# Eight cores, head of an attention and Mamba kernel: the core's own context computed on VectorE instead of loaded, and one weight load moved up

## The chip, the cores and the metric

The kernel runs on all eight cores of one Trainium2 chip. The cores don't talk to each other. The time is the device time of the slowest core in us; the median of several runs counts. TensorE is written PE in the rows, VectorE DVE, ScalarE ACT, GpSimd POOL, and SyncE SP (its queue of DMA issues SPq, that of ScalarE ACTq).

## The reference, cut to what matters

```python
# x: (4, 256, 256), ctx_1024: (4, 256, 128), mask: (4, 256)
x = x + L0_xattn(layernorm(x), ctx_1024, mask, Wq, Wk, Wv, Wo)      # 16 heads, 8 of keys and values, head width 128
x = x + L0_ffn(layernorm(x), ...)                                   # 8 experts, 2 of them per token, and a shared one
x = x + L1_xattn(ctx_1024, layernorm(x), in_proj_w, conv_w, ...)    # a selective scan along the context
x = x + L1_ffn(layernorm(x), ...)                                   # weights rounded to 8 bits

def L1_xattn(hidden_states, z, ...):
    x = einsum('bld,ed->bel', hidden_states, in_proj_w)             # 256 channels, 256 steps
    x = silu(conv_general_dilated(x, conv_w, padding=[(3, 0)]) + conv_b)
    # dt, B, C by projections of x; state = state * exp(dt * A) + dt * x * B, step by step from zero; y = C . state
    return swapaxes((y + D * x) * silu(z), 1, 2)
```

The keys and values of the first layer and the scan of the third both start from `ctx_1024`. The scan is causal: step t depends on the steps before it alone.

## The kernel before

A core works on one sequence of the four and one half of its 256 tokens (`half` is 0 or 1). Both halves of the tokens are normalised and taken through the attention; each core outputs its own 128 tokens. For the scan the core needs its own 128 steps of the context and, if `half` is 1, the 128 steps before them. The host lays these out as `ctx_seq`: 256 steps, in which the first 128 are the past (zeros for `half` 0) and the last 128 the core's own. The tile is `seq`. Beside it the core loads the whole context, transposed, as the tile `ctx`, for keys and values. `past_flag` is a column of 128 values, each of them `half`; before the change it stood among the late constants.

All small constants lie in one array `small`, whose columns the list `SMALL` orders. The first `EARLY` entries are loaded first (by ScalarE's queue, semaphore `early_in`), the others later (by SyncE's, `small_in`). ScalarE's queue issues three loads at the start: the early constants, `seq`, the mask. SyncE's queue issues, in this order: the tokens `xs` (L240), the first two heads' query weights (L241), `ctx` (L242), the first two key heads' weights (L243, 128 KB, `wk_in[0]`), the other key weights (L244), the late constants (L246), more query weights (L247), the value weights (L248), and the rest.

There is no scheduler: each engine's program is written out by hand and the engines meet at semaphores. The head of it is this.

- TensorE runs eight warm-up matmuls on a tile of zeros (L396), then the projection of `seq` by `in_w` (L400, semaphore `in_filled`), then the transposes of the normalised tokens (`ln_transpose`, L295, which waits for `xn_ready`), the spread of the mask (L406), `queries(0)` (L343), `fill(0)` (the first two heads' keys, L308, which waits for `ctx_in` and `wk_in[0]`), and `scores(0)` (L355). Eight rounds of attention follow.
- VectorE waits for the tokens, makes the statistics of the layer norm (L743, L746, and L749, which adds epsilon and sets `mv_ready`), waits for the inverse root, normalises (`normalise`, L758), waits for `early_in`, and convolves (`conv`, L765 and L768, which waits for `in_filled`).
- GpSimd computes the inverse root by a power (`inverse_root`, L1064) between the two.
- ScalarE copies the transposed tokens (`xnt`), the queries and the keys out of PSUM by one helper (L558).

VectorE's `link` makes the next instruction wait until the one in it has finished.

Of the kernel before, what the change touches and what calls it, by code (L numbers as in the profile page):

```python
# [10 lines left out]
ALU = mybir.AluOpType  # L11
# [3 lines left out]
P = 128  # L15
CORES = 8
B, T, D = 4, 256, 256
# [18 lines left out]
NS, RANK, TAPS = 16, 8, 4  # L36
XP = RANK + 2 * NS
ET = 2
# [8 lines left out]
         -0.13674769705383674, 0.07836166801762622, -0.02958850739253811, 0.005253457797007794]  # L47

SMALL = [
    ("ident", P), ("in_w", ET * P), ("conv_w", ET * TAPS), ("conv_b", ET), ("xp_w", ET * XP), ("dt_w", ET * P), ("dt_b", ET),  # L50
    ("a_log", ET * NS), ("d_skip", ET), ("past_flag", 1), ("xp_scale", 1),
    ("g_scale", J1), ("u_scale", J1), ("route_w", DB * 10), ("lower", E * E),
]
EARLY = 4
SMALL_AT = {}
SMALL_COLS = 0
for _name, _n in SMALL:
# [26 lines left out]
def build_program(nc, x, ctx_t, ctx_seq, wkv, wq, wo, ffn0, ffn1, small, mask, down_scale, bc_rows, out):  # L84
    stack = ExitStack()
    with stack:
        def sb(name, shape, dt=F32):
            return stack.enter_context(nc.sbuf_tensor(name, shape, dt))

        def sem(name):  # L90
            return stack.enter_context(nc.semaphore(name))
# [3 lines left out]
        ctx = sb("ctx", [P, T])  # L95
        seq = sb("seq", [P, T])
# [86 lines left out]
        def small_(name):  # L183
# [3 lines left out]
        ident, in_w, xp_w, dt_w = (small_(n) for n in ("ident", "in_w", "xp_w", "dt_w"))  # L187
        conv_w, conv_b, dt_b, d_skip = (small_(n) for n in ("conv_w", "conv_b", "dt_b", "d_skip"))
        past_flag, route_w = small_("past_flag"), small_("route_w")


        early_in, small_in, seq_in, ctx_in, x_in, wv_in, mask_in, dsc_in, wo_in = (
            sem(n) for n in ("early_in", "small_in", "seq_in", "ctx_in", "x_in", "wv_in", "mask_in", "dsc_in", "wo_in"))
        wk_in = [sem(f"wk_in{i}") for i in range(2)]
        wq_in = [sem(f"wq_in{i}") for i in range(3)]
        w0_in = [sem(f"w0_in{k}") for k in range(CHUNKS)]
# [42 lines left out]
        def _(sp):  # L239
            sp.dma_start(xs[:, :, :], x).then_inc(x_in, 16)  # L240
            sp.dma_start(wq_sb[:, 0, :, 0:2 * P], wq[0][:, :, 0:2 * P]).then_inc(wq_in[0], 16)  # L241
            sp.dma_start(ctx[:, :], ctx_t).then_inc(ctx_in, 16)  # L242
            sp.dma_start(wkv_sb[:, 0:2 * P], wkv[:, 0:2 * P]).then_inc(wk_in[0], 16)  # L243
            sp.dma_start(wkv_sb[:, 2 * P:G * P], wkv[:, 2 * P:G * P]).then_inc(wk_in[1], 16)  # L244
            late = SMALL_AT[SMALL[EARLY][0]][0]
            sp.dma_start(sm[:, late:], small[:, late:]).then_inc(small_in, 16)  # L246
# [40 lines left out]
        def _(pe):  # L287
# [106 lines left out]
            pe.wait_ge(zeros_ready, 1)  # L394
            for _ in range(WARM_START):
                mm(bank[2][:, 0:D], yz[:, 0, :], yz[:, :, :].rearrange("p e l -> p (e l)"), start=True, stop=True)  # L396
            pe.wait_ge(early_in, 16)
            pe.wait_ge(seq_in, 16)
            for e in range(ET):
                last = mm(misc[:, e * T:(e + 1) * T], in_w[:, e * P:(e + 1) * P], seq[:, :], start=True, stop=True)  # L400
            last.then_inc(in_filled, 1)
# [147 lines left out]
        def _(act):  # L549
# [9 lines left out]

            early = SMALL_AT[SMALL[EARLY][0]][0]  # L560
            act.dma_start(sm[:, 0:early], small[:, 0:early]).then_inc(early_in, 16)
            act.dma_start(seq[:, :], ctx_seq).then_inc(seq_in, 16)
            act.dma_start(mask_row[:, :], mask.unsqueeze(0)).then_inc(mask_in, 16)

            def fill_copy(i):
# [166 lines left out]
        def _(dve):  # L732
            v_ = nc.vector
            chain = [0]

            def link(ins):
                chain[0] += 1
                ins.then_inc(v_chain, 1)
                dve.wait_ge(v_chain, chain[0])

            def statistics(n, blocks, source=None):
                for tb in blocks:
                    last = v_.bn_stats(bn[:, tb, :], xs[:, tb, :] if source is None else source)  # L743
                link(last)
                for tb in blocks:
                    last = v_.bn_aggr(mv[:, tb, :], bn[:, tb, :])  # L746
                link(last)
                at = slice(blocks[0], blocks[-1] + 1)
                v_.tensor_scalar(rstd[:, at].unsqueeze(2), mv[:, at, 1:2], EPS, None, ALU.add).then_inc(mv_ready, 1)  # L749
# [5 lines left out]
            def normalise(n, blocks):  # L755
                dve.wait_ge(rstd_ready, n + 1)
                for tb in blocks:
                    last = v_.tensor_scalar(xn[:, tb, :], xs[:, tb, :], mv[:, tb, 0:1], rstd[:, tb:tb + 1], ALU.subtract, ALU.mult)  # L758
                last.then_inc(xn_ready, 1)

            def conv(e):
                dve.wait_ge(in_filled, 1)
                w = conv_w[:, e * TAPS:(e + 1) * TAPS]
                i = misc[:, e * T:(e + 1) * T]
                link(v_.tensor_scalar(xc[:, e, :], i, w[:, TAPS - 1:TAPS], conv_b[:, e:e + 1], ALU.mult, ALU.add))  # L765
                for back in range(1, TAPS):
                    o = xc[:, e, back:T]
                    last = v_.scalar_tensor_tensor(o, i[:, 0:T - back], w[:, TAPS - 1 - back:TAPS - back], o, ALU.mult, ALU.add)  # L768
                    if back < TAPS - 1:
                        link(last)  # L770
                last.then_inc(conv_done, 1)
# [129 lines left out]

            dve.wait_ge(x_in, 16)
            statistics(LN_ATT, BOTH)
            normalise(LN_ATT, BOTH)
            dve.wait_ge(early_in, 16)
            conv(0)
            conv(1)
            mask_parts()
            gated_inputs(0)
# [285 lines left out]
```

## Time and profile before

| | us |
|---|---|
| median of 3 runs | 149.18 (148.28 to 149.81) |
| profiled execution | 147.76 |
| span of its slowest core (core 2) | 145.8 |

VectorE is busy for 77% of the span, the matmuls of TensorE for 93%, ScalarE 52%, GpSimd 30%.

The head differs from core to core. For each core of the profiled execution, in us from its first instruction: the span, the landing of `seq` (1.18 and the time from issue to landing) and of the first keys' weights (2.49 and the same), the end of L749, the start of L400, L295, L308 on TensorE (weight load; the matmul for the waiting L308 of cores 2 and 4) and of the first matmul of L355.

| core | span | seq in | keys' weights in | L749 ends | L400 | L295 | L308 | L355 |
|---|---|---|---|---|---|---|---|---|
| 0 | 143.7 | 5.1 | 9.9 | 5.50 | 5.95 | 7.19 | 10.21 | 12.23 |
| 1 | 145.0 | 5.7 | 9.5 | 6.47 | 7.45 | 8.31 | 11.49 | 13.51 |
| 2 | 145.8 | 6.0 | 12.2 | 5.82 | 6.70 | 7.56 | 12.32 | 14.20 |
| 3 | 143.9 | 4.6 | 9.1 | 5.46 | 6.05 | 7.14 | 10.34 | 12.36 |
| 4 | 145.1 | 4.9 | 11.6 | 5.33 | 6.79 | 7.65 | 11.71 | 13.59 |
| 5 | 144.7 | 6.3 | 10.6 | 6.38 | 6.39 | 8.06 | 11.09 | 13.11 |
| 6 | 144.4 | 4.8 | 10.0 | 5.55 | 6.85 | 7.72 | 10.90 | 12.92 |
| 7 | 144.9 | 5.3 | 9.5 | 6.19 | 7.28 | 8.15 | 11.33 | 13.35 |

In a timeline a row is one instruction or a run of like ones: its start, its duration, the engine, the line, what it writes and reads, the count, and in brackets how long the engine was idle before it and what ended that. L12 is line 12 of the kernel.

### The profile page before, as it was taken

The numbers are of one execution on the slowest core, as the hardware profiler recorded it, in microseconds if no ns is written. First come the engines' busy times: TensorE is split into PE (matmuls) and PEld (weight loads), VectorE is DVE, ScalarE is ACT, GpSimd is POOL, SyncE is SP. The second block draws the span as 40 slices with busy tenths as digits, with TensorE's granted clock in tenths as the row PEclk, the third lists the DMA queues.
The fourth block names the chain that finished last, engine by engine and source line by source line (L and its number), as shares of the span: only waits on it lengthen the run. The fifth ranks groups of instructions, "written<-read, shape, count | busy, mean of one in ns | idle before, by whom it ended". The sixth has DMA issues, their size and how long they took to land.

```text
span 145.8 us, 2033 instructions; the slowest of 8 cores (143.7 to 145.8 us)
## 1 busy us (share of the span) xinstructions
PE 135.7 (93%) x644; PEld 100.8 (69%) x644; DVE 111.9 (77%) x284; ACT 75.4 (52%) x191; POOL 43.1 (30%) x36
## 2 busy tenths in 40 slices
PE   6994999998799999999999999999999999988892
PEld 5862678456486868686685786577777777866791
DVE  0476537996979698999993778799799999886331
ACT  3034567949949696959598621234627222211330
POOL 2100000009341625439419969250500001002000
PEclk9999999999999999999999999999999999999999
DMA  3889915899990299537999800000000000000001
GB/s 97 162 120 368 332 56 119 107 363 297 341 406 30 18 229 353 227 21 103 87 257 316 367 29 0 0 0 0 2 4 0 0 0 0 0 2 0 4 0 36
DMA packets 4652, 17.70 MB, mean 121 GB/s; under 512 B 514, under 2 KB 1698, under 8 KB 3746
## 3 DMA queue, kind: packets, MB, share of 16 engines
q1 hardware_dynamic: 4352, 17.24, 42.9%
q10 hardware_dynamic: 290, 0.33, 0.9%
q8 instruction: 5, 0.08, 0.2%
q14 instruction: 5, 0.04, 0.1%
HBM read 17.42 MB, written 0.16 MB: 121 GB/s over the span
## 4 chain that ended last, share of the span: by engine, by line
PE 45%; DVE 16%; DMA 13%; POOL 10%; ACT 7%; issue 5%; SPq 1%; POOLq 0%; DVEq 0%
PE bank L461 13%; PE bank L482 7%; DMA c_rows<-bc_rows 7%; DMA w<-in_wkv 7%; POOL ring L1076 5%; PE bank L355 4%; DVE dtu L798 4%; PE bank L343 4%; POOL ypair L1089 3%; PE bank L528 3%; DVE ring L810 3%; PE bank L389 3%; PE bank L472 2%; PE bank L379 2%; DVE prob L836 2%
## 5 line engine op out<-in xcount | busy, mean ns | idle before, releaser
L1076 POOL TENSOR_TENSOR ring<-dtu,b_rows 128x1024 f32<-128x1024 f32 x8 | 22.9, 2865 | 34.7 <-DVE dtu L804 26.4
L810 DVE TENSOR_TENSOR_SCAN ring<-da,ring 128x1024 f32<-128x1024 f32 x8 | 24.1, 3012 | 3.4 <-POOL ring L1076 3.4
L461 PE MATMUL bank<-w,xnt 128*128 128x352 f32 x80 | 25.2, 460 | 0.0
L609 ACT ACTIVATE prob<-prob,s_min 128x256 f32<-128x256 f32 x32 | 15.9, 497 | 10.7 <-DVE s_min L836 10.7
L461 PEld LDWEIGHTS bank<-w,xnt 128*128 128x128 f32 x80 | 15.0, 189 | 7.0
L558 ACT ACTIVATE pt<-bank 128x512 f32<-128x512 f32 (+1 forms) x26 | 13.5, 551 | 10.8 <-PE bank L472 10.8
L389 PE MATMUL bank<-wo_sb,ot 128*128 128x256 f32 x64 | 15.8, 388 | 0.9 <-ACT ot L558 0.9
L355 PE MATMUL bank<-kt,qt 128*128 128x256 f32 x64 | 15.2, 380 | 0.8 <-ACT kt L558 0.8
L379 PE MATMUL bank<-pt,vv 128*128 128x512 f32 x32 | 15.2, 598 | 0.5 <-ACT pt L558 0.5
L1089 POOL TENSOR_TENSOR ypair<-ypair,ring 128x512 f32<-128x512 f32 x7 | 11.1, 1580 | 15.6 <-DVE ring L817 15.0
L602 ACT ACTIVATE da<-dtt,acoef 128x255 f32<-128x255 f32 x32 | 14.3, 499 | 2.0 <-DVE dtu L804 2.0
L343 PE MATMUL bank<-xnt,wq_sb 128*128 128x256 f32 x64 | 15.2, 381 | 0.0
L836 DVE CUSTOM_DVE_ANT_0 prob<-bank,mask_bias 128x256 f32<-128x256 f32 x32 | 12.0, 419 | 3.3 <-PE bank L355 3.0
L482 PE MATMUL bank<-w,pt 128*128 128x256 f32 (+1 forms) x60 | 14.5, 379 | 0.0
L1064 POOL TENSOR_TENSOR rstd<-rstd,neg_half 128x1 f32<-128x1 f32 (+1 forms) x6 | 3.8, 639 | 35.7 <-DVE rstd L749 33.1
L389 PEld LDWEIGHTS bank<-wo_sb,ot 128*128 128x128 f32 x64 | 11.5, 190 | 3.9 <-ACT ot L558 1.6
L355 PEld LDWEIGHTS bank<-kt,qt 128*128 128x128 f32 x64 | 12.0, 190 | 2.7 <-issue 1.2
L343 PEld LDWEIGHTS bank<-xnt,wq_sb 128*128 128x128 f32 x64 | 12.1, 190 | 1.9 <-issue 0.3
L686 ACT ACTIVATE prob<-bank 128x352 f32<-128x352 f32 x10 | 4.6, 464 | 14.7 <-PE bank L461 14.7
L482 PEld LDWEIGHTS bank<-w,pt 128*128 128x128 f32 (+1 forms) x60 | 10.7, 190 | 1.1
L849 DVE TENSOR_SCALAR prob<-prob,s_inv 128x256 f32<-128x256 f32 x32 | 11.0, 406 | 0.3
L369 PEld LDWEIGHTS bank<-sm,prob 128*128 128x128 f32 x64 | 7.3, 141 | 4.8 <-issue 3.2
(147 smaller groups left out, 199.8 us busy)
## 6 DMA issues: line engine op xcount, KB each, us to landing
w<-in_ffn SPq DMA_DIRECT2D x5, 1088.0 KB, 13.7
b_rows<-bc_rows SPq DMA_DIRECT2D x4, 512.0 KB, 6.3
wo_sb<-in_wo SPq DMA_DIRECT2D x1, 2048.0 KB, 16.2
wq_sb<-in_wq SPq DMA_DIRECT2D x1, 1024.0 KB, 11.5
c_rows<-bc_rows SPq DMA_DIRECT2D x4, 256.0 KB, 9.3
wq_sb<-in_wq SPq DMA_DIRECT2D x1, 768.0 KB, 11.9
raw_down<-in_ffn SPq DMA_DIRECT2D x1, 768.0 KB, 16.3
raw_gate<-in_ffn SPq DMA_DIRECT2D x1, 768.0 KB, 17.0
```

The costliest lines, as they stand in the source:

```text
L343: last = mm(bank[2][:, h * T:(h + 1) * T], wq_sb[:, half, d, w], xnt[:, d, :], start=d == 0, stop=d == DB - 1)
L355: last = mm(bank[3 + h][:, tb * T:(tb + 1) * T], qt[:, g % 2, h, tb * P:(tb + 1) * P], kt[:, g, :], start=True, stop=True)
L379: last = mm(bank[7][:, :], vv[:, s, g * P:(g + 1) * P], pt[:, g % 2, s, :, :].rearrange("p h t -> p (h t)"), start=s == 0, stop=s == ST - 1)
L389: last = mm(sums[tb][:, 0:D], ot[:, g, h, tb * P:(tb + 1) * P], wo_sb[:, 2 * g + h, :], start=g == 0 and h == 0, stop=g == G - 1 and h == 1)
L461: last = mm(bank[2 + 2 * n + m % 2][:, 0:CH], xnt[:, d, tb * P:(tb + 1) * P], w0[k][:, at:at + CH], start=d == 0, stop=d == DB - 1)
L482: last = mm(sums[tb][:, 0:D], hidt[0:rows, m % HT, n, :], w0[k][0:rows, DOWN_AT + n * D:DOWN_AT + (n + 1) * D], start=m == ITEMS_OF[tb][0] ...
L602: nc.scalar.activation(da[:, p % 2, i, e, 1:T], dtt[:, e, 1:T], ACT.Exp, scale=acoef[:, e, v:v + 1]).then_inc(da_ready, 1)
L609: last = nc.scalar.activation(p, p, ACT.Exp, bias=s_min[:, i:i + 1], scale=-1.0, accum_out=s_sum[:, i:i + 1])
L810: v_.tensor_tensor_scan(chained, da[:, p % 2, :, :, :].rearrange("p n e l -> p (n e l)"), chained, 0.0, ALU.mult, ALU.add).then_inc(scanne ...
L836: last = v_.tensor_tensor_reduce(out=prob[:, g % PR, h, tb, :], in0=bank[3 + h][:, tb * T:(tb + 1) * T], in1=mask_bias[:, :], scale=-(floa ...
L1076: gp.tensor_tensor(ring[:, p % 2, :, :, :], dtu[:, :, :].unsqueeze(1).to_broadcast([P, 2, ET, T]), b_rows[:, at:at + 2, :].unsqueeze(2).to ...
L1089: gp.tensor_tensor(ypair[:, :, :, :], ypair[:, :, :, :], ring[:, p % 2, :, :, T - P:T], ALU.add).then_inc(y_added, 1)
```

## The change

The load of `ctx_seq` is gone. ScalarE's queue loads `ctx`, the whole context, in its place (semaphore `ctx_in`), and SyncE's queue no longer does, so the first keys' weights follow the first queries' weights there. `past_flag` moves to the early constants. Three instructions on VectorE make `seq` from `ctx` and `past_flag` (f): the first half is ctx0 * f, the second is ctx0 - ctx0 * f + ctx1 * f. They stand between the statistics and `normalise`, and TensorE waits for them (`seq_ready`) instead of for the two loads. VectorE's wait for `early_in` moves into them.

```diff
 SMALL = [
-    ("ident", P), ("in_w", ET * P), ("conv_w", ET * TAPS), ("conv_b", ET), ("xp_w", ET * XP), ("dt_w", ET * P), ("dt_b", ET),
-    ("a_log", ET * NS), ("d_skip", ET), ("past_flag", 1), ("xp_scale", 1),
+    ("ident", P), ("in_w", ET * P), ("conv_w", ET * TAPS), ("conv_b", ET), ("past_flag", 1), ("xp_w", ET * XP), ("dt_w", ET * P), ("dt_b", ET),
+    ("a_log", ET * NS), ("d_skip", ET), ("xp_scale", 1),
     ("g_scale", J1), ("u_scale", J1), ("route_w", DB * 10), ("lower", E * E),
 ]
-EARLY = 4
+EARLY = 5
@@ SyncE
             sp.dma_start(xs[:, :, :], x).then_inc(x_in, 16)
             sp.dma_start(wq_sb[:, 0, :, 0:2 * P], wq[0][:, :, 0:2 * P]).then_inc(wq_in[0], 16)
-            sp.dma_start(ctx[:, :], ctx_t).then_inc(ctx_in, 16)
             sp.dma_start(wkv_sb[:, 0:2 * P], wkv[:, 0:2 * P]).then_inc(wk_in[0], 16)
@@ TensorE
                 mm(bank[2][:, 0:D], yz[:, 0, :], yz[:, :, :].rearrange("p e l -> p (e l)"), start=True, stop=True)
-            pe.wait_ge(early_in, 16)
-            pe.wait_ge(seq_in, 16)
+            pe.wait_ge(seq_ready, 1)
             for e in range(ET):
                 last = mm(misc[:, e * T:(e + 1) * T], in_w[:, e * P:(e + 1) * P], seq[:, :], start=True, stop=True)
@@ ScalarE
             act.dma_start(sm[:, 0:early], small[:, 0:early]).then_inc(early_in, 16)
-            act.dma_start(seq[:, :], ctx_seq).then_inc(seq_in, 16)
+            act.dma_start(ctx[:, :], ctx_t).then_inc(ctx_in, 16)
             act.dma_start(mask_row[:, :], mask.unsqueeze(0)).then_inc(mask_in, 16)
@@ VectorE
+            def own_context():
+
+                dve.wait_ge(early_in, 16)
+                dve.wait_ge(ctx_in, 16)
+                link(v_.tensor_scalar(seq[:, 0:P], ctx[:, 0:P], past_flag, None, ALU.mult))
+                link(v_.tensor_tensor(seq[:, P:T], ctx[:, 0:P], seq[:, 0:P], ALU.subtract))
+                v_.scalar_tensor_tensor(seq[:, P:T], ctx[:, P:T], past_flag, seq[:, P:T], ALU.mult, ALU.add).then_inc(seq_ready, 1)
@@
             dve.wait_ge(x_in, 16)
             statistics(LN_ATT, BOTH)
+            own_context()
             normalise(LN_ATT, BOTH)
-            dve.wait_ge(early_in, 16)
             conv(0)
```

## Rows read from the trace of the kernel before

**Rows 1.** Spans and granted clock by core.
```profile
core 0: 143.7 us, clock 1.000
core 1: 145.0 us, clock 1.000
core 2: 145.8 us, clock 1.000
```

**Rows 2.** Timelines of cores 0, 1, 2: start, us, instruction.
```profile
12.23 1.97 PE L355 MATMUL bank<-kt,qt 128*128 128x256 f32 x8 [0.78 <-ACT kt L558]
...
13.51 1.97 PE L355 MATMUL bank<-kt,qt 128*128 128x256 f32 x8 [0.78 <-ACT kt L558]
...
14.20 1.97 PE L355 MATMUL bank<-kt,qt 128*128 128x256 f32 x8 [0.78 <-ACT kt L558]
```

**Rows 3.** Chain that ended last, core 2: start, us, what.
```profile
1.18 0.64 SPq L241
...
1.86 0.58 SPq L242
...
2.49 9.69 DMA w<-in_wkv
...
12.32 1.12 PE bank L308 x4
```

**Rows 4.** Timeline of core 1, 7 to 12 us.
```profile
7.37 0.74 DVE L758 TENSOR_SCALAR xn<-xs,mv,rstd 128x256 f32<-128x256 f32 x2 [0.90 <-POOL rstd L1064]
7.45 0.84 PEld L400 LDWEIGHTS bank<-seq,sm 128*128 128x128 f32 x4
...
8.31 0.57 PEld L295 LDWEIGHTS bank<-sm,xn 128*128 128x128 f32 x4
...
11.49 0.84 PEld L308 LDWEIGHTS bank<-ctx,w 128*128 128x128 f32 x4
```

**Rows 5.** Timeline of core 2, 1 to 8 us.
```profile
1.18 0.44 ACTq L562 DMA_DIRECT2D seq<-in_ctx_seq  x1
...
5.65 0.17 DVE L749 TENSOR_SCALAR rstd<-mv 128x2 f32<-128x2 f32 x1
5.97 0.71 POOL L1064 TENSOR_TENSOR rstd<-rstd,neg_half 128x2 f32<-128x2 f32 x1 [4.52 <-DVE rstd L749]
6.70 0.84 PEld L400 LDWEIGHTS bank<-seq,sm 128*128 128x128 f32 x4
6.72 0.74 DVE L758 TENSOR_SCALAR xn<-xs,mv,rstd 128x256 f32<-128x256 f32 x2 [0.90 <-POOL rstd L1064]
...
7.56 0.57 PEld L295 LDWEIGHTS bank<-sm,xn 128*128 128x128 f32 x4
```

**Rows 6.** DMA issues, core 2: KB each, us from issue to landing.
```profile
wq_sb<-in_wq SPq DMA_DIRECT2D x1, 256.0 KB, 7.4
...
seq<-in_ctx_seq ACTq DMA_DIRECT2D x1, 128.0 KB, 4.8
ctx<-in_ctx_t SPq DMA_DIRECT2D x1, 128.0 KB, 7.4
```

**Rows 7.** Groups by form, VectorE: busy us, mean ns of one.
```profile
L758 DVE TENSOR_SCALAR xn<-xs,mv,rstd 128x256 f32<-128x256 f32 x5 | 2.0, 409 | 2.1 <-POOL rstd L1064 2.1
...
L1000 DVE TENSOR_TENSOR yz<-yz,ys 128x128 f32<-128x128 f32 x2 | 0.6, 291 | 1.2 <-ACT yz L698 1.2
```

**Rows 8.** GpSimd's inverse root beside VectorE, and alone; timelines of core 2.
```profile
94.10 0.68 DVE L817 TENSOR_TENSOR ring<-ring,c_rows 128x512 f32<-128x512 f32 x1
94.26 0.92 POOL L1064 TENSOR_TENSOR rstd<-rstd,neg_half 128x1 f32<-128x1 f32 x1 [2.70 <-DVE rstd L749]
...
122.11 0.55 POOL L1064 TENSOR_TENSOR rstd<-rstd,neg_half 128x1 f32<-128x1 f32 x1 [17.69 <-DVE rstd L749]
```

**Rows 9.** Windows of core 2; the last column is GB/s of its transfers.
```profile
6.00:8.00 2.00, 2.00 (x12) 1.72 (x12) 0.74 (x2) 0.00 (x0) 0.68 (x1) 1.00 0.92 87
8.00:10.00 2.00, 1.73 (x10) 1.11 (x9) 1.83 (x4) 0.92 (x2) 0.00 (x0) 1.00 0.74 120
```

More of the change, by code:

```diff
@@ L189, in build_program @@
         past_flag, route_w = small_("past_flag"), small_("route_w")
-        early_in, small_in, seq_in, ctx_in, x_in, wv_in, mask_in, dsc_in, wo_in = (
-            sem(n) for n in ("early_in", "small_in", "seq_in", "ctx_in", "x_in", "wv_in", "mask_in", "dsc_in", "wo_in"))
+        early_in, small_in, seq_ready, ctx_in, x_in, wv_in, mask_in, dsc_in, wo_in = (
+            sem(n) for n in ("early_in", "small_in", "seq_ready", "ctx_in", "x_in", "wv_in", "mask_in", "dsc_in", "wo_in"))
         wk_in = [sem(f"wk_in{i}") for i in range(2)]
```

## The prediction

> **What bounds the kernel now.** I read first the spans of the eight cores [rows 1], because the time is that of the slowest: core 2 with 145.8 us, then 145.1, 145.0, 144.9, 144.7, 144.4, 143.9 and 143.7. The profiled execution took 147.76 us, so 1.96 us lie outside the span. Every core was granted TensorE's upper clock as its mean, so the differences are not clock over the whole span. The reader is to see next where the first scores begin (the first matmul of L355) on each core (the small table has all eight) [rows 2]: 12.23 us on core 0, 13.51 on core 1, 14.20 on core 2. Span less that start is 131.47, 131.49 and 131.60 us on these three, and 131.51 to 131.59 on the other five. Two us of difference at the start of the scores come out at the end within 0.13 us. So everything behind the first scores runs as one train with the same length on every core, and whatever the head (the first 14 us) gains or loses on the slowest core is gained or lost in the time, one to one. The ends of later transfers differ between the cores by more than that and don't show. The long transfer in the middle of the chain is therefore no bound of its own.
>
> Then the chain of core 2 [rows 3]: it begins with SyncE's issues and the transfer of the first keys' weights, 9.69 us from its issue at 2.49 to its landing at 12.18, and the first keys' matmul (fill 0, L308) starts at 12.32. The tensor engine had finished the first queries by then. Core 4, whose L308 starts at 11.71, is the other core that waited for the weights. The timeline of core 1 shows a head without that wait [rows 4]: warm-up matmuls until 7.45, the own sequence's projection (L400), the transposes of the normalised tokens (L295) at 8.31, L308 at 11.49, scores at 13.51. From L295 to L308 is 3.18 us and from L295 to the scores 5.20 us, all back to back on TensorE and ScalarE. With the same steps core 2, whose L295 starts at 7.56 [rows 5], would come to L308 at 10.74 and to the scores at 12.76. It loses 1.4 us to the weights.
>
> **First keys' weights right behind the first queries' weights.** The issue moves from 2.49 to 1.86, the place of the context's [rows 3], and 128 KB no longer go ahead of it in SyncE's queue. Nothing is added to that queue: all later loads move up by one issue too. When do the weights land? The nearest rows of the same queue on core 2 are the queries' weights, issued at 1.18 with 7.4 us to landing (8.6), the context, issued at 1.86 with 7.4 us (9.3), and the keys' weights at 12.18 [rows 3, 6]. Best end: they take over the context's landing, 9.3. Worst end that still uses the order: they stay 2.9 us behind what goes ahead of them, which is now the queries' weights, so 8.6 + 2.9 = 11.5. Between them, by bytes: 1093 KB were landed at 12.18 (tokens 256, early constants 197, sequence 128, queries' weights 256, context 128, keys' weights 128), and without one piece of 128 KB at the same mean rate it is 10.8 us. I take 10.8. Core 2 needs them at about 11.05 (10.74 and the delay of 0.31 worked out below), so the wait of 1.08 us is gone on the middle value; on the worst one core 2 starts L308 at about 11.6 and the scores at 13.5.
>
> **The context in the sequence's place on ScalarE's queue.** It is the same size and form, so its landing is that of the sequence: on core 2 issued at 1.18, 4.8 us to landing, 5.98 [rows 5, 6]. On the eight cores the landings lie between 4.6 and 6.3 us. The early constants get one column more (512 bytes in all), and the late ones lose one: nothing.
>
> **The three instructions on VectorE (own_context).** They stand behind the first statistics and ahead of normalise. No row shows them at 128x128 with these operands. The bounds: the tensor_tensor of L1000 at 128x128 took 0.291 us, the tensor_scalar of L758 at 128x256 took 0.409 [rows 7], and a tensor_scalar on two columns took 0.17 (L749) [rows 5]. So each costs between 0.17 and 0.41. I take 0.29 for each, since L1000 has the width and the two inputs. With the two links in between (0.02 each, as the gaps of the chain show) that is 0.9 us, ends 0.55 to 1.25. VectorE had been waiting for that long anyway: the statistics end at 5.82 on core 2 (L749, start 5.65 and 0.17), GpSimd's inverse root runs from 5.97 to 6.68, and normalise could start at 6.72 [rows 5]. The gap is 0.9 us, so the cover is exact, and every part of the cost above 0.9, or a context that lands after the statistics, delays normalise. On core 2 the context lands at 5.98: own_context ends at 6.88 instead of 6.72, 0.16 us late. The wait also gates TensorE: L400 had its operands by DMA and stood only behind the warm-ups, which ended at 6.70 on core 2, 7.45 on core 1, 6.39 on core 5 [rows 4, 5] (the small table has all cores). Now it starts at the end of own_context and 0.07 us: 6.95 on core 2 (0.25 later), 6.47 + 0.97 = 7.44 on core 1 (no later), and, with the statistics of core 5 ending at 6.38 and its context at 6.3, 7.35 there (0.96 later). Behind L400 in TensorE's queue stand the transposes, the mask's matmul and the first queries; the transposes wait for the slower of L400's 0.86 us and of normalise. Core 5 had its transposes at 8.06 because of normalise and gets 8.21 through L400. The two convolutions on VectorE begin later by up to 0.25 us, and the first scores' VectorE work still waits for TensorE (0.64 us idle on every core), which covers that.
>
> **GpSimd beside VectorE.** The inverse root now runs beside own_context; before it ran beside an idle VectorE. The same instruction took 0.55 us alone at 122.11 and 0.92 at 94.26, where VectorE's tensor_tensor with both inputs in SBUF lay over its start [rows 8]. That is 0.37 us more; the lower bound is zero (it slips between two instructions of VectorE), the upper 0.45 (it is held until own_context ends, and then needs the 0.40 us that it took after the end of that tensor_tensor, which ended at 94.78). I take 0.37. The Trainium skill (SBUF — State Buffer, section Who interferes with whom) says that a VectorE instruction with two SBUF inputs and a GpSimd instruction that reads SBUF block one another; by that rule the slower value is the one that comes, and the trace's pair of 0.55 and 0.92 agrees. Without this term the sum below would be 0.19 us better.
>
> With it, normalise ends 0.37 us later on every core. Transposes then start: core 1 at 8.50 (8.31 before: it had 0.2 us between the end of normalise and the transposes), core 2 at 7.87, core 5 at 8.43, core 7 at about 8.23, core 4 unchanged at 7.65. Adding 5.20 us to the scores: core 1 13.70, core 2 13.07 (13.5 at the worst landing), core 5 13.5, core 7 13.4, core 4 12.9, and cores 0, 3 and 6 under 13.
>
> **The sum.** The slowest start of scores goes from 14.20 (core 2) to 13.70 (core 1), so -0.5 us; without GpSimd's term it is 13.51, so -0.7. What is late next is not a transfer but the warm-ups' end together with VectorE's head. I take -0.6 us: the profiled execution's 147.76 becomes 147.2. The three timed runs (148.28 to 149.81, median 149.18) lie 0.5 to 2.1 us above it. I put the same -0.6 on the median: 148.6 us, 0.4% faster.
>
> **Rivals.**
> First, more than that. The timed runs are slower than the profiled one by 1.4 us in the median, and what differs from core to core is in the head, where transfers spread most: these weights land from 9.1 to 12.2 us over the eight cores, while the warm-ups end between 5.95 and 7.45. If the 1.4 us are a later landing of these weights, they go too: 149.18 - 0.6 - 1.4 = 147.2. For it speaks the spread of the transfers; against it, that the tokens' landing (4.0 to 5.2 us) or work outside the span could vary just as well, and that would stay.
>
> Second, no effect. The weights land at 12.2 as before, because the 16 engines move rows of 1 KB at the pace at which memory gives them, whatever the order: 87 and 120 GB/s in the windows from 6 to 8 and 8 to 10 us of core 2 [rows 9] speak for a slow stretch that has little to do with order. Core 2 keeps its 14.20, other cores gain 0.3 us of delay below it: 149.2, with 149.5 at the costlier ends of VectorE's terms. Against it: the context, issued ahead of them, landed 2.9 us earlier.
>
> Third, slower. The layer norm now stands behind a transfer that it never waited for. Each us by which the context on ScalarE's queue lands after the statistics is added to normalise, transposes, queries and scores of that core. From the landing to the scores it is 0.97 + 0.86 + 5.20 = 7.0 us, so the gain is gone from a landing at 7.2 on any core and the time is 1% longer from 8.7. The latest of the eight is 6.3, and in SyncE's queue the context landed between 5.9 and 10.3. If in a run one core sees it at 8.7: 150.7 us. It is the slowest core that counts, so one is enough. What speaks against it is that the sequence had the same place and size.
>
> **How the numbers follow.** Forecast 0.58 (148.1 to 149.0), first rival 0.20 (146.9 to 147.9), second 0.15 (149.1 to 149.8), third 0.07 (around 150.7). Likeliest: 148.6. The range runs from 147.1, most of the first rival, to 149.8, all of the second: it leaves out the third and the lower end of the first, some 12 in 100. A change within 1% (1.5 us) is about what a measurement of this kernel can't tell from none. Faster by more (under 147.7) is the larger part of the first rival and a little of the forecast, 0.19; slower by more (over 150.7) is half of the third and a little spread, 0.05; within 0.76.
>
> **What would show it.** In the changed profile: no core's L308 waits for the keys' weights, which land before 11.1; three VectorE instructions of 0.2 to 0.4 us each, ending about 0.9 us after the statistics; GpSimd's first inverse root at about 1.1 us instead of 0.71; L400 later than the warm-ups' end on the cores with early warm-ups; spans still 131.5 us longer than the first scores' start; the slowest first scores at 13.5 to 13.7. The prediction is wrong if a transfer still ends the head, if that 131.5 changes (something behind the scores then depended on the order of loads), or if the timed runs differ by something outside the head.

## The result, and the profile after

| | before | changed |
|---|---|---|
| median of 20 runs, us | 149.18 (148.12 to 150.14) | 147.64 (147.16 to 170.30) |
| ratio, 95% interval | | 0.9948 (0.9928 to 0.9969) |
| same, run again (e12) | | 0.9914 (0.9886 to 0.9941) |
| profiled execution, us | 147.76 | 148.61 |
| slowest span, us | 145.8 (core 2) | 146.5 (core 6) |

By the ratio the change makes the kernel faster by 0.5%, 0.8 us, with an interval that ends below 1; 0.6 us was forecast. By the medians of all 20 runs it is 1.5 us, a quotient of 0.990. Ratios, medians and counts of cores below are over undisturbed runs, those in which no die had cores at a low clock and whose time is within 1.5% of the fastest of their kernel; a single core with a somewhat lower clock can push a run over that bound, so the table of the experiments also has a wider count of such cores, over all runs in which no core's mean clock was under 0.96.

The profiled execution of the changed kernel is not one of its better ones, and is slower than that of before. The spans [rows 1 for before], granted clock last:

```profile
core 0: 145.0 us, clock 1.000
core 1: 144.3 us, clock 1.000
...
core 4: 145.3 us, clock 1.000
...
core 6: 146.5 us, clock 1.000
```

Core 6 ends 1.2 us behind the next. The chain that ended last on it begins like that of before [rows 3]: a transfer of the first keys' weights, only issued earlier (1.85 instead of 2.49) and longer (11.05 us instead of 9.69). Start, us, what:

```profile
1.85 11.05 DMA w<-in_wkv
14.91 1.97 PE bank L354 x8
```

The head of core 6, to be read against rows 5 and rows 3:

```profile
1.18 0.44 ACTq L560 DMA_DIRECT2D ctx<-in_ctx_t  x1
...
6.41 0.17 DVE L747 TENSOR_SCALAR rstd<-mv 128x2 f32<-128x2 f32 x1
6.49 0.29 DVE L763 TENSOR_SCALAR seq<-ctx,sm 128x128 f32<-128x128 f32 x1
6.72 0.71 POOL L1070 TENSOR_TENSOR rstd<-rstd,neg_half 128x2 f32<-128x2 f32 x1 [5.28 <-DVE rstd L747]
6.82 0.29 DVE L764 TENSOR_TENSOR seq<-ctx,seq 128x128 f32<-128x128 f32 x1
7.14 0.35 DVE L765 SCALAR_TENSOR_TENSOR seq<-ctx,sm,seq 128x128 f32<-128x128 f32 x1
...
7.47 0.74 DVE L756 TENSOR_SCALAR xn<-xs,mv,rstd 128x256 f32<-128x256 f32 x2
...
7.55 0.73 PEld L398 LDWEIGHTS bank<-seq,sm 128*128 128x128 f32 x4 [0.34 <-DVE seq L765]
...
8.30 0.57 PEld L294 LDWEIGHTS bank<-sm,xn 128*128 128x128 f32 x4
...
13.03 1.10 PE L307 MATMUL bank<-ctx,w 128*128 128x256 f32 x4 [1.17 <-DMA w<-in_wkv]
...
14.91 0.45 PE L354 MATMUL bank<-kt,qt 128*128 128x256 f32 x1 [0.78 <-ACT kt L556]
```

The three new instructions (L763 to L765) take 0.29, 0.29 and 0.35 us and fill 6.49 to 7.49. Normalise (now L756) starts 0.89 us after the end of the statistics (6.58), as it started 0.90 us after it before [rows 5]. GpSimd's inverse root (now L1070) takes 0.71 us, the same as before, with VectorE busy beside it. The keys' matmul (now L307) waited 1.17 us for its weights.

Core 4 shows the other kind of core, whose weights were in time, to be read against rows 4:

```profile
7.79 0.73 PEld L398 LDWEIGHTS bank<-seq,sm 128*128 128x128 f32 x4 [2.00 <-DVE seq L765]
...
8.54 0.57 PEld L294 LDWEIGHTS bank<-sm,xn 128*128 128x128 f32 x4
...
11.72 0.84 PEld L307 LDWEIGHTS bank<-ctx,w 128*128 128x128 f32 x4
...
13.74 1.53 PE L354 MATMUL bank<-kt,qt 128*128 128x256 f32 x6 [0.78 <-ACT kt L556]
```

From the transposes (L294) to the keys' weight load (L307) it takes 3.18 us and to the first scores (L354) 5.20, both as on core 1 of before. The span less the first scores' start is 131.6 us on both cores (145.3 - 13.74, 146.5 - 14.91), and 131.5 to 131.6 on all eight. So nothing behind the first scores changed. Core 4's first scores are late for a reason at the other end: its warm-ups had ended at 6.2, and its projection (L398) stood behind VectorE's head, whose statistics ended at 6.82.

Over the eight cores of this execution, 0 to 7, the keys' weights landed at 11.5, 8.1, 11.0, 8.8, 8.2, 11.3, 12.8 and 8.3 us. Four are earlier than any of before (9.1 to 12.2), four are not.

### The profile page after: what moved, and what is told of

It reads as the page before. It is cut to its first block, busy times and chain, and to the rows that moved or that the text cites. A ratio compares the mean times of both kernels' runs of the same rounds, so it can differ in the third digit from the quotient of the medians.

```text
span 146.5 us, 2034 instructions; the slowest of 8 cores (144.3 to 146.5 us)
## 1 busy us (share of the span) xinstructions
PE 136.4 (93%) x644; PEld 101.3 (69%) x644; DVE 112.8 (77%) x287; ACT 75.4 (51%) x191; POOL 43.0 (29%) x36
## 4 chain that ended last, share of the span: by engine, by line
PE 45%; DVE 16%; DMA 15%; POOL 10%; ACT 7%; issue 5%; SPq 1%; POOLq 0%; DVEq 0%
PE bank L459 13%; DMA w<-in_wkv 8%; PE bank L480 7%; DMA c_rows<-bc_rows 7%; POOL ring L1082 5%; PE bank L354 4%; DVE dtu L804 4%; PE bank L342 4%; POOL ypair L1095 3%; PE bank L526 3%; DVE ring L816 3%; PE bank L388 3%; PE bank L470 2%; PE bank L378 2%; DVE prob L842 2%
## 5 line engine op out<-in xcount | busy, mean ns | idle before, releaser
L556 ACT ACTIVATE pt<-bank 128x512 f32<-128x512 f32 (+1 forms) x26 | 13.5, 550 | 10.8 <-PE bank L470 10.8
L354 PE MATMUL bank<-kt,qt 128*128 128x256 f32 x64 | 15.2, 380 | 0.8 <-ACT kt L556 0.8
L1070 POOL TENSOR_TENSOR rstd<-rstd,neg_half 128x1 f32<-128x1 f32 (+1 forms) x6 | 3.8, 638 | 36.5 <-DVE rstd L747 33.9
L388 PEld LDWEIGHTS bank<-wo_sb,ot 128*128 128x128 f32 x64 | 11.5, 190 | 3.9 <-ACT ot L556 1.7
L354 PEld LDWEIGHTS bank<-kt,qt 128*128 128x128 f32 x64 | 12.0, 190 | 2.7 <-issue 1.1
```

Of the source, the lines that this page charges most:

```text
L354: last = mm(bank[3 + h][:, tb * T:(tb + 1) * T], qt[:, g % 2, h, tb * P:(tb + 1) * P], kt[:, g, :], start=True, stop=True)
L388: last = mm(sums[tb][:, 0:D], ot[:, g, h, tb * P:(tb + 1) * P], wo_sb[:, 2 * g + h, :], start=g == 0 and h == 0, stop=g == G - 1 and h == 1)
```

## The experiments

A core is called late below when its span is 146.0 us or more at a mean granted clock of 0.997 or more; slow-clocked when the clock is below 0.997. The kernel before ran beside them on each of three chips: e1 to e4 on the first, e5 to e8 on the second, e9 to e12 on the third. The changed kernel's own row stands beside 20 runs of before of which no times by core are on record. e8 has one execution, its profile.

| kernel | runs | median us | ratio (95%) | late cores | slow-clocked cores | slow-clocked, wider count |
|---|---|---|---|---|---|---|
| before, first chip | 14 | 148.74 | | 20 of 112 | 4 | 21 of 216 |
| before, second chip | 18 | 148.46 | | 23 of 144 | 5 | 15 of 200 |
| before, third chip | 18 | 148.93 | | 26 of 144 | 10 | 13 of 160 |
| changed | 19 | 147.62 | 0.9948 (0.9928 to 0.9969) | 4 of 152 | 1 | 1 of 152 |
| e12 changed again | 11 | 147.76 | 0.9914 (0.9886 to 0.9941) | 1 of 88 | 0 | 1 of 96 |
| e1 order only | 7 | 148.27 | 0.9940 (0.9889 to 0.9991) | 4 of 56 | 1 | 6 of 88 |
| e2 spare load | 9 | 148.84 | 0.9965 (0.9922 to 1.0009) | 20 of 72 | 3 | 5 of 80 |
| e3 own context twice | 10 | 148.67 | 0.9997 (0.9953 to 1.0041) | 32 of 80 | 0 | 1 of 88 |
| e4 keys packed | 6 | 147.47 | 0.9881 (0.9833 to 0.9929) | 0 of 48 | 0 | 0 of 48 |
| e5 queue only | 12 | 148.56 | 0.9997 (0.9958 to 1.0037) | 13 of 96 | 3 | 3 of 96 |
| e6 both packed | 8 | 147.24 | 0.9906 (0.9874 to 0.9939) | 0 of 64 | 0 | 0 of 64 |
| e7 fillers | 10 | 148.94 | 1.0017 (0.9987 to 1.0048) | 62 of 80 | 0 | 0 of 80 |
| e9 no making | 9 | 147.51 | 0.9909 (0.9877 to 0.9941) | 1 of 72 | 0 | 0 of 72 |
| e10 before, packed | 6 | 147.13 | 0.9889 (0.9844 to 0.9934) | 0 of 48 | 0 | 0 of 48 |
| e11 keys first | 6 | 147.28 | 0.9887 (0.9848 to 0.9927) | 0 of 48 | 0 | 0 of 48 |

The counts tell more than the ratios, whose intervals are some 0.2 to 0.5% to each side and which are not quotients of the medians shown: for e1, e2 and e4 they lie 0.3 to 0.4% below them (the medians give 0.997, 1.001 and 0.991). Before has 69 late and 19 slow-clocked cores among 400 (49 of 576 in the wider count), changed has 5 and 1 among 240 (2 of 248). By runs: of the 50 of before, 44 have a core at 146.0 us or more (median 148.63 us in the 27 where none of them is slow-clocked, 149.46 in the 17 with a slow-clocked core) and six have none (147.74). Of the 30 of the changed kernel five have one, and the 25 without are at 147.61. So a run without such a core takes about the same time in both kernels (for before, six runs from 147.45 to 148.06 say so), and the gain is that such runs became the rule.

**Was it the load in front?** e2 puts a load of 128 KB back between the queries' and the keys' weights in the changed kernel.

```diff
+            sp.dma_start(spare[:, :], ctx_seq).then_inc(spare_in, 16)
             sp.dma_start(wkv_sb[:, 0:2 * P], wkv[:, 0:2 * P]).then_inc(wk_in[0], 16)
```

> The changed kernel, with a load of 128 KB that nobody waits for put back between the first queries' weights and the first keys' weights. If the gain comes from the load that is gone in front of the keys' weights, it goes: these weights wait again on the slowest cores as before, ratio to before 1.000 (0.998 to 1.003). If the bytes in front don't matter and the gain has another source, the ratio stays at 0.995.

Measured 0.9965, which the interval leaves open on both sides, but late cores are 20 of 72, as many in share as before and more (28% against 17%), and three are slow-clocked. In its profile the weights landed between 9.2 and 13.2 us, at 12.2 or later on four of the eight cores. With these gapped weights, putting a load in front of them brings the late cores back. That the load alone makes them late is too much to say, as the packed weights of e10, below, stand behind the same load and are not late.

**Was order alone enough?** e1 only exchanges the two issues in the kernel before.

```diff
-            sp.dma_start(ctx[:, :], ctx_t).then_inc(ctx_in, 16)
             sp.dma_start(wkv_sb[:, 0:2 * P], wkv[:, 0:2 * P]).then_inc(wk_in[0], 16)
+            sp.dma_start(ctx[:, :], ctx_t).then_inc(ctx_in, 16)
```

> The kernel before, with the first keys' weights issued ahead of the context on SyncE's queue; nothing else. Fill 0 needs both, so by the theory that 128 KB in front of the later of the two is what counts, the pair lands as late as before: ratio to before 1.000, within 0.003. The rival, that the weights alone are slow (rows of 1 KB at a stride of 8 KB) and the context light, has the weights land about 0.7 us or more earlier on the slowest core and the context right behind them: ratio 0.995.

Measured 0.994, with an upper end of 0.9991: the rival's number, not mine (though the medians of the table give 0.997). Late cores fall to 4 of 56. Slow-clocked ones do not fall as far: 6 of 88 in the wider count, against 21 of 216 in the kernel before and 2 of 248 in the changed one. In its profile the context lands 0.3 to 1.2 us behind the weights on every core; on five cores the pair is in by 10.6, on three it is not (11.7, 12.3, 13.3), which is no earlier than in the profile of before (10.6, 11.6 and 12.2 for its latest three). So order alone has a part of the gain by the counts, the traces don't show how, and my theory for this kernel, that only the bytes in front of the later piece count, is not borne out.

**Was another queue enough?** e5 moves the context's load to the end of ScalarE's queue in the kernel before; nothing is dropped and nothing computed.

```diff
@@ SyncE
-            sp.dma_start(ctx[:, :], ctx_t).then_inc(ctx_in, 16)
@@ ScalarE
             act.dma_start(mask_row[:, :], mask.unsqueeze(0)).then_inc(mask_in, 16)
+            act.dma_start(ctx[:, :], ctx_t).then_inc(ctx_in, 16)
```

> The kernel before, with the context's load moved from SyncE's queue to the end of ScalarE's (behind the sequence and the mask); no work on VectorE, and all bytes still loaded. If it is the piece in front of the keys' weights in SyncE's own queue that makes them late, this has the whole gain: ratio to before 0.990 to 0.995, few cores over 146 us, few with a lower mean clock. If it is the bytes in all, the ratio is 0.998 to 1.002.

Measured 0.9997, late cores 13 of 96: no gain. The profile says why: the context itself is now the last of the two, 11.3 to 13.1 us on all eight cores. The keys' weights had landed by 9.2 on four of them, and between 11.3 and 12.8 on the other four. The piece at the end of ScalarE's queue has no better place than the fourth in SyncE's. What the change does with one load, both keys and sequence from the context that lands at 4.8 to 5.9 us, is therefore more than a move.

**What do the three instructions cost?** e9 leaves them out and keeps the loads, so it scans the context as loaded and leaves out the choice of past and own half; its output is not the reference's. e3 does them twice.

```diff
# e9
-            pe.wait_ge(seq_ready, 1)
+            pe.wait_ge(early_in, 16)
+            pe.wait_ge(ctx_in, 16)
-                last = mm(misc[...], in_w[...], seq[:, :], start=True, stop=True)
+                last = mm(misc[...], in_w[...], ctx[:, :], start=True, stop=True)
...
-            own_context()
# e3, in own_context
+                link(v_.tensor_scalar(...)); link(v_.tensor_tensor(...)); link(v_.scalar_tensor_tensor(...))
```

> The changed kernel without the three instructions on VectorE: L399 projects the whole context as it was loaded, in place of the core's own sequence (so the past and the own half are not selected), and waits for the two loads as before the change. The loads are those of the changed kernel. By the theory that the loads give the whole gain and the three instructions cost next to nothing: same ratio as the changed kernel in this call, within 0.001 (median of the cores' spans 144.8 to 145.0 against 145.0). If the three instructions cost what the start of L398 lost on cores with early warm-ups (0.3 to 1 us), the median of the cores' spans is 144.5 to 144.7 and the ratio 0.003 to 0.005 lower.

> The changed kernel, with the three instructions on VectorE done twice (six, 1.0 us more ahead of normalise and of L398). If VectorE's head is what ends last on the slowest core where no weights are late, the slowest core starts its scores up to 1.0 us later than in the changed kernel, less what the cores with late weights hide: ratio to before 0.999 to 1.002. If the late weights set nearly every run, it stays at 0.995 to 0.997.

e9: 0.9909 beside 0.9914 for the changed kernel on the same chip (e12), and a median core span of 144.9 us in both. As they stand, the three instructions cost nothing that this can tell, with intervals of 0.3% to each side. e3: 0.9997 against 0.9948 (not run side by side), median core span 145.7 against 145.0, late cores 32 of 80. In its trace normalise starts 1.87 to 1.89 us after the end of the statistics on seven cores, 0.97 later than before: the cover of 0.9 us was exact, and was used up by the first three. On the median core 0.7 us of it reached the span.

**Is it the gaps in memory?** e4 is the changed kernel and e10 the kernel before with the first keys' weights as an array of their own: 128 rows of 1 KB, one behind the other, in place of one row of 1 KB in every 8 KB. e6 is e4 with the same for the first queries' weights.

```diff
-            sp.dma_start(wkv_sb[:, 0:2 * P], wkv[:, 0:2 * P]).then_inc(wk_in[0], 16)
+            sp.dma_start(wkv_sb[:, 0:2 * P], wk_first).then_inc(wk_in[0], 16)
...
-            "wkv": wkv,
+            "wkv": wkv, "wk_first": wkv[:, 0:2 * P],
```

> The changed kernel, with the first keys' weights laid out by the host as an array of their own (128 rows of 1 KB without gaps, in place of a stride of 8 KB). If the stride makes them late, the latest landing of the eight cores falls from 12.8 to under 11 us and the ratio to before to 0.990 to 0.993. If it is the queue and the state of the engines, nothing changes: latest landing 11 to 13 us, ratio 0.995.

> The kernel before, with only the first keys' weights laid out as an array of their own without gaps; order, queues and bytes as before. If the gaps are what makes these weights late (as the changed kernel with the same edit suggests), that edit alone has most of the gain: ratio to before 0.990 to 0.993, under 5% of the cores over 146 us. If the place in the queue is, it has little: 0.997 to 1.000.

> The changed kernel, with the first keys' weights and the first queries' weights each laid out as an array of their own, without gaps. By the theory that VectorE's head is what ends last once the weights are in time, it is no faster than with the keys' weights alone packed: ratio to before 0.986 to 0.990, largest clean span 145.5 to 146. If the first queries' weights are late on some cores (9.4 to 9.6 us landed on two cores of that kernel), the ratio falls by a further 0.001 to 0.002.

All three have no late core at all (0 of 160): e4 at 0.9881 and e10 at 0.9889, both a little below the 0.990 to 0.993 expected, and e6 at 0.9906. e10 is the telling one: order, queues, bytes and VectorE's program are those of before, and the keys' weights, still fourth in the queue, land between 7.6 and 10.5 us on the eight cores instead of 9.1 to 12.2. Cores 0 and 7 of e10, us from issue (2.5) to landing in the last column:

```profile
w<-in_wk_first SPq DMA_DIRECT2D x1, 128.0 KB, 7.7
...
w<-in_wk_first SPq DMA_DIRECT2D x1, 128.0 KB, 8.0
```

In e4 they land between 6.8 and 10.6 and in e6 at 8.0 at the latest. e6 is no faster than e4 (0.9906 is just above the 0.986 to 0.990 expected): with the weights in time the head is bound elsewhere. The Trainium skill (DMA: Bandwidth & Descriptors, section Latency and other measured facts) says that copies lose rate when the rows lie at large power-of-two pitches (207 GB/s at 512 KiB, 164 at 2 MiB, 103 at 4 MiB, for rows of 16 KiB), and advises to pad the pitch or lay tiles out contiguously. In this case the lateness went with packing at a pitch of 8 KB and rows of 1 KB, far below those pitches; whether the cause is the same was not tried.

**Does the wait have a second price?** e7 fills the wait of the kernel before with eight matmuls.

```diff
             queries(0)
+            for _ in range(8):
+                mm(bank[3][:, 0:P], ident, ident, start=True, stop=True)
             pe.wait_ge(ctx_in, 16)
             fill(0)
```

> The kernel before, with eight matmuls of 128 columns, whose result nobody reads, between the first queries and the wait for the context and the keys' weights. Theory: a core whose tensor engine idles long in that wait is later granted the lower clock for some 3 us, which is the second price of late weights; filled, no core falls below a mean clock of 0.997 (before: 21 of 216), while every core that had no wait loses 1 to 1.6 us: median of the cores' spans 146 to 146.5, largest about 147 to 147.5, ratio 0.990 to 1.000. Rival: the lower clock has nothing to do with the wait, and a tenth of the cores still shows it: spans up to 149.5, ratio 1.005 to 1.010.

No core is slow-clocked (0 of 80; before on the same chip 5 of 144), the median core span rises to 146.4, the largest is 147.1. The ratio, 1.0017, is a little above what I expected, since the fillers took 1.9 us (from the first queries' weight load to fill 0's it is 3.51 us on cores 1 and 2, 1.62 on core 1 of before). With 5 of 144 in the control, 0 of 80 alone would prove little; the wider count has 15 of 200 in the control, in 12 of its 25 runs, and still 0 of 80 with the fillers, in ten runs, which is hard to put down to chance. The trace of a slow-clocked core shows the rest: core 0 of e2, whose span is 147.8 us though its scores start at 14.41. First the keys' matmul with its wait and the first scores, then windows (the clock stands third from the end):

```profile
8.67 1.97 PE L346 MATMUL bank<-xnt,wq_sb 128*128 128x256 f32 x8
12.53 1.10 PE L311 MATMUL bank<-ctx,w 128*128 128x256 f32 x4 [1.89 <-DMA w<-in_wkv]
14.41 3.32 PE L358 MATMUL bank<-kt,qt 128*128 128x256 f32 x8 [0.78 <-ACT kt L560]
```

```profile
11.00:12.00 1.00, 0.00 (x0) 0.00 (x0) 0.96 (x4) 0.27 (x1) 0.00 (x0) 1.00 0.93 275
...
14.00:15.00 1.00, 0.59 (x3) 0.52 (x4) 0.40 (x1) 0.69 (x3) 0.00 (x0) 0.93 1.08 422
15.00:16.00 1.00, 1.00 (x4) 0.82 (x3) 0.03 (x1) 0.00 (x0) 0.00 (x0) 0.50 1.09 384
...
17.00:18.00 1.00, 1.00 (x3) 0.22 (x3) 0.23 (x1) 1.00 (x4) 0.00 (x0) 0.50 0.54 205
18.00:19.00 1.00, 1.00 (x5) 0.37 (x3) 0.78 (x7) 0.09 (x1) 0.00 (x0) 0.86 0.36 152
```

TensorE was idle from 10.6 to 12.5 (no matmul in the window from 11 to 12). At about 14.9 its clock falls to 0.50, the level of 1.2 GHz, and is back at 2.4 GHz in the window from 18 to 19; eight matmul passes of the first scores take 3.32 us in place of 1.97 [rows 2]. Span less first scores is 133.4 us on this core, 1.8 more than on most others. The Trainium skill (TensorE: Matmul & The Clock Gate, section Part 1: The HAM clock gate) says that the clock has these two levels and that idleness brings the lower. The trace agrees on the levels, and here the fall followed idle time, though 2.4 us after it. A shorter wait was followed by the same fall: core 1 of the trace of e12, with 133.2 us behind its first scores, had waited 1.11 us, and its granted clock averaged 0.70 from 14 to 15 us and 0.50 for the two us after.

```profile
12.58 1.10 PE L307 MATMUL bank<-ctx,w 128*128 128x256 f32 x4 [1.11 <-DMA w<-in_wkv]
```

In all other traces the part behind the first scores stayed at 131.5 to 131.9 us, also behind longer waits: 1.17 us on core 6 of the changed kernel, 1.36 on core 7 of e2, and 1.73 on core 5 of e1, whose queries ended at about 11.5 and whose keys' matmul started at 13.27. These three cores kept their clock. So the length of the wait alone does not decide, and what does was not tried.

**GpSimd beside VectorE.** e8 puts a tensor_tensor of 128x512 with both inputs in SBUF right behind the statistics of the changed kernel.

```diff
+            v_.tensor_tensor(xn[:, :, :], xs[:, :, :], xs[:, :, :], ALU.mult)
             own_context()
```

> The changed kernel, with one more tensor_tensor of 128x512 with both inputs in SBUF (0.69 us, its result is overwritten) right behind the first statistics, so that it lies over the start of GpSimd's inverse root. If two SBUF inputs on VectorE hold GpSimd's instruction, the root takes 0.9 to 1.2 us instead of 0.71. If not, it stays at 0.71.

```profile
6.63 0.69 DVE L910 TENSOR_TENSOR xn<-xs 128x512 f32<-128x512 f32 x1
6.87 1.01 POOL L1071 TENSOR_TENSOR rstd<-rstd,neg_half 128x2 f32<-128x2 f32 x1 [5.42 <-DVE rstd L747]
7.23 0.28 DVE L763 TENSOR_SCALAR seq<-ctx,sm 128x128 f32<-128x128 f32 x1
```

The root takes 1.01 us, on all eight cores, in place of 0.71: VectorE's two-input instruction over its start holds it. In the changed kernel a tensor_scalar with one tensor input stands there, and the two-input one starts 0.10 us after the root did (6.82 against 6.72) and is shorter (0.29 against 0.69 us); neither it nor the root took longer. Whether the order or the length makes the difference was not tried apart.

**A further version.** e11 builds on e6: the keys' weights ahead of the queries', and fill 0 ahead of the mask and the queries on TensorE, its copy ahead of the queries' on ScalarE.

```diff
             ln_transpose(XN_ATT, bank[0], BOTH)
+            pe.wait_ge(ctx_in, 16)
+            fill(0)
...
             queries(0)
-            pe.wait_ge(ctx_in, 16)
-            fill(0)
```

> The changed kernel with both first weights as arrays without gaps, the keys' ahead of the queries', and fill 0 ahead of the mask's matmul and the first queries on TensorE, its copy ahead of the queries' on ScalarE. The keys need no layer norm, so their matmul fills the time in which ScalarE copies the tokens, and the scores follow the queries' copy at once. L295 to the scores falls from 5.2 us to 4.4 to 4.7 if both weights land before 9 us: ratio to before 0.983 to 0.987. If the weights, now needed earlier, are late again: 0.990 to 0.995, with spans over 146 us back.

Measured 0.9887, no better than e4, e6 or e10. The weights are in time (5.0 to 6.5 us, the queries' at 7.0 to 7.7), but from the transposes to the scores it is still 4.91 us. Core 0, the slowest:

```profile
6.75 0.29 DVE L763 TENSOR_SCALAR seq<-ctx,sm 128x128 f32<-128x128 f32 x1 [0.89 <-DMA ctx<-in_ctx_t]
...
8.56 0.57 PEld L294 LDWEIGHTS bank<-sm,xn 128*128 128x128 f32 x4
...
9.10 0.73 PEld L307 LDWEIGHTS bank<-ctx,w 128*128 128x128 f32 x4
...
10.79 1.59 PEld L342 LDWEIGHTS bank<-xnt,wq_sb 128*128 128x128 f32 x8 [0.33 <-issue]
...
13.47 1.59 PEld L354 LDWEIGHTS bank<-kt,qt 128*128 128x128 f32 x8 [1.09 <-ACT qt L556]
```

The queries start 2.23 us behind the transposes, 1.57 before (9.87 and 8.30 on core 6 above): fill 0 and the mask's matmul no longer hide under ScalarE's copy, they delay the queries. 0.3 us is left, below what six runs resolve. The first line shows a second loss: with the keys' weights ahead, the context landed at up to 6.7 us, and VectorE waited for it behind the statistics. Normalise started 1.81 us after them on this core and 1.60 on core 1, in place of 0.90. That is the mechanism of the prediction's third rival.

**Control.**

> The changed kernel as it is, for comparison on this chip: 0.992 to 0.997, under 4% of the cores over 146 us, under 1% with a lower mean clock.

0.9914, 1 late core of 88, and 1 slow-clocked of 96 in the wider count, the one shown above: a ratio a little better than expected and than in the first 20 runs.

## Why the prediction was right, and where it was not

The number came close by the ratio (-0.8 us against -0.6), and this is in part luck: the forecast moved the slowest core's first scores of one profile from 14.20 to 13.70, and in the profile after they start at 14.91. The steps one by one:

*One train behind the first scores, 131.5 us long.* Right in every trace of this study (131.5 to 131.9), except on cores whose TensorE clock fell behind the wait (133.2 and 133.4), a case that the prediction didn't have.

*The keys' weights land at 10.8 us and the wait is gone.* Wrong in the profiled execution: four of eight cores were at 11.0 to 12.8, and the slowest core waited 1.17 us, as core 2 had waited 1.08. By the prediction's own sign, a transfer that still ends the head, this step failed there. I took a mean rate over bytes for something that came in two kinds in this execution: in time (8.1 to 8.8 us), or late (11.0 and more). What the change moved is how often a core is so late that it ends over 146 us, from 17% to 2% of the cores, and since the slowest of eight counts, that is the result. The mechanism (these weights, waiting behind a load of 128 KB) was the right one, as e2 shows, with one condition that the forecast lacked: the rows have gaps between them in memory (e4, e10).

*Three instructions, 0.9 us, exactly covered.* Measured 1.00 us from first start to last end, the last term being 0.35 instead of 0.29. Normalise lost nothing (0.89 to 0.91 us behind the statistics on all eight cores), since the first instruction starts 0.09 us ahead of the end of the statistics; e9 finds no cost and e3 shows the cover at its end. It does lose where the context lands behind the statistics: on core 1 of e12, where it came less than 0.1 us after them, normalise started 1.06 us behind them.

*GpSimd's root 0.37 us longer.* Wrong size: 0.00. The nearest row had a two-input instruction over the root's start [rows 8]; here that one comes second. e8 gives 0.30 with a longer one over the start. The prediction's sentence on the Trainium skill (SBUF — State Buffer, section Who interferes with whom) has such a pair block one another. The trace of e8 agrees; in the changed kernel the pair lay over each other for 0.29 us (L764 from 6.82, the root from 6.72) and took 0.29 and 0.71 us, no longer than alone or beside an idle VectorE. The measurement decides: the overlap by itself is not the term. The prediction also counted the term by half: its sum with it ends at -0.5 us and without it at -0.7, and it took -0.6 in between.

*What is late next: warm-ups and VectorE's head, 13.5 to 13.7.* Right in size for the cores with weights in time: 13.61 and 13.74 are the latest of them in the profiled execution. On both it is VectorE's head alone, since L398 waited for it; the warm-ups had ended 1.0 and 1.6 us before. e3, which lengthens just that, moves the time.

*The sum.* -0.6 us was forecast, -0.5% is -0.8 us. The excess over it is small, within the interval of the first 20 runs and outside that of e12 (-0.9%). What the forecast had wrong or left out points that way: the 0.37 us that did not come, and the slow clock behind a wait.

*The rivals.* The first (the runs' 1.4 us over the profiled execution are later weights) has more than a small part: the median of the 20 runs, 147.64, lies in its band (146.9 to 147.9) and not in that of the forecast (148.1 to 149.0), while the ratio, put on 149.18, gives 148.4, inside the forecast's; e12's ratio gives 147.9. It was put down to later landings alone; a share is the clock, since in before's runs a late core is worth 0.9 us and one with the slow clock 1.7 (148.63 and 149.46 against 147.74). The second (no effect, memory's pace) is out as put, but its reason, that these rows of 1 KB come slowly for a cause that is not the order, is what e4 and e10 found. The third didn't appear in the changed kernel's profile, where the context landed at 4.8 to 5.9 us; e11 shows its mechanism, at 0.7 to 0.9 us.

**What stays open.** Why a gapped load is in time on one core and late on its neighbour; which waits bring the slow clock; how much of the gain the order alone (e1) has, on seven runs whose traces are no earlier than those of before; whether it is the pitch of 8 KB that makes the gapped rows late, or something else in how they lie.

## What to carry to other kernels

When the slowest of several cores counts, a transfer that is late on one core in six costs its full lateness in most runs: count how many cores of how many runs are late, and don't work with the mean. Ahead of a rearrangement of queues and of work on an engine to save a load, look at how the late piece lies in memory: packing 128 KB into an array of its own gave here, with nothing else changed, as much as the whole change. Small work put into an engine's wait was free here up to the length of that wait (0.9 us), and from there on was charged at 0.97 us of the 1.04 added on its engine and 0.7 in the median span.

## What the runs showed of the hardware that was not expected

- A wait of TensorE of about 1.9 us was followed, 2.4 us after its end, by some 3 us at the granted clock 0.50, which cost 1.8 us; so was one of 1.11 us in another trace, and waits of 1.17 to 1.73 us in three others were not. By the wider count 49 of 576 cores of before had a mean clock under 0.997, 2 of 248 of the changed kernel, and none of the 240 of e4, e6, e10 and e7.
- 128 rows of 1 KB at a pitch of 8 KB, fourth in the queue, landed at 9.1 to 12.2 us; the same rows without gaps in the same place at 7.6 to 10.5.
- GpSimd's power on two columns took 0.71 us beside a tensor_scalar and then a tensor_tensor of VectorE (all eight cores of the changed kernel's profile; 0.80 on one core of e12's), and 1.01 with a longer tensor_tensor of two SBUF inputs already running.
